# Uneven shares of tokens among the four cores of a batch, with one program for each place

## The edit

A batch item's cores own 1280, 1024, 896 and 896 tokens. Their K and V cover 1280, 2304, 2944 and 2944 tokens: the first two places compute no K or V of tokens that are not there. Each engine's stream holds three programs, and a core branches to its own by its index. In the first place the activations of 1280 tokens between the two FFN matrices do not fit in SBUF, so it goes through the FFN in two passes of 640 tokens and loads W1, W2 and Wo in each. The columns of a matmul follow the stretch: 428 or less for K, V and Q and 320 for W1 in the first place, 342, 512, 450 or 448 in the last ones.

In the last stage the output projection now runs weight block by weight block, as the second FFN matrix does, instead of output tile by output tile. The second stage's weights share one load order with the first's: six slots in the first place, the four main slots and up to four others elsewhere. In the first place the transposed kv has two buffers.

```diff
+class Part:
+    def __init__(self, name, own, stretches, passes, period, main_slots, early_slots):
...
+        self.kseg = [pieces(n + 2) for n in stretches]
+        self.vseg = [pieces(n) for n in stretches]
...
+        self.kvbuf = 2 if 2 * 256 * self.nblk <= KVT_BYTES // 2 else 1
+        self.fw = passes[0][1] // 2
+        self.nt = passes[0][1] // P
+        self.nout = 4 * self.nt * len(passes)
...
+PARTS = (
+    Part("a", 1280, (1280,), ((0, 640), (640, 640)), 118, 6, 0),
+    Part("b", 1024, (1280, 1024), ((0, 1024),), 184, 4, 2),
+    Part("c", 896, (1024, 1024, 896), ((0, 896),), 208, 4, 2),
+)
+PART_OF = (0, 1, 2, 2)
+STARTS = (0, 1280, 2304, 3200)
...
+                def main(it):
...
+                    for k in range(16):
+                        mm = t.matmul(bank(j % 4)[:, :n], wt[:, P * k:P * (k + 1)],
+                                      xnT[:, k, c0:c0 + n], start=(k == 0), stop=(k == 15))
+                    mm.then_inc(s_mm, 1)
...
-                    for tc in range(8):
-                        bk = bank((tc + 4) % 8)
-                        for k4 in range(4):
...
+                def second(p):
+                    for eo in range(4):
+                        for ch in range(20):
+                            i = 80 * p + 20 * eo + ch
+                            wt = block(("F2", i))
+                            if eo == 0 and ch < 16:
+                                t.wait_ge(s_ge, 2 * FC * p + 2 * (4 * ch + 4))
+                            elif eo == 0 and ch == 16:
+                                t.wait_ge(s_yl, 16 * (p + 1))
+                            for tc in range(q.nt):
+                                n = 4 * q.nt * p + q.nt * eo + tc
+                                bk = bank(out_tile(n)[3])
...
+                                for f in range(4):
+                                    r = 4 * ch + f
+                                    if ch < 16:
+                                        lhs = act_part(r, P * tc, P)
+                                    else:
+                                        lhs = yT[:, r - 64, P * tc:P * (tc + 1)]
+                                    mm = t.matmul(bk, lhs, wt[:, 512 * f:512 * (f + 1)],
+                                                  start=(r == 0), stop=(r == 79))
+                                if ch == 19:
+                                    mm.then_inc(s_o, 1)
+                            if ch < 19:
+                                mm.then_inc(s_k3, 1)
+                second(0)
+                for p in range(1, len(q.passes)):
+                    t.wait_ge(s_ob, 4 * q.nt * p - 4)
+                    for fc in range(FC * p, FC * (p + 1)):
+                        for th in range(2):
+                            main(("F1", fc, th))
+                    second(p)
...
+        def by_core(engine, k):
+            place = engine.partition_id() % CPB
+            with engine.If(place < 1):
+                parts[0][k](engine)
+            with engine.Else():
+                with engine.If(place < 2):
+                    parts[1][k](engine)
+                with engine.Else():
+                    parts[2][k](engine)
```

More of the change, by code:

```diff
@@ L64, with pieces, rows_of, third @@
[L64 to L67, removed]
+O_CONST = 207424
+O_KVT, KVT_BYTES = 0, 6144
+def pieces(n, top=512):
+    k = -(-n // top)
+    w = -(-n // k)
+    w += w % 2
+    return [(a, min(w, n - a)) for a in range(0, n, w)]
+def rows_of(n, top=512):
+    return [(a, min(top, n - a)) for a in range(0, n, top)]
+class Part:
+    def __init__(self, name, own, stretches, passes, period, main_slots, early_slots):
+        self.name, self.own, self.stretches, self.passes = name, own, stretches, passes
+        self.period = period
+        self.ns = len(stretches)
+        self.first = [sum(stretches[:t]) for t in range(self.ns)]
+        self.halo = self.first[-1]
+        self.owncol = self.halo + 2
+        self.cols = sum(stretches) + 2
+        self.ntile = sum(stretches) // P + 1
+        self.kseg = [pieces(n + 2) for n in stretches]
+        self.vseg = [pieces(n) for n in stretches]
+        self.nb = [-(-n // BLK) for n in stretches]
+        self.boff = [sum(self.nb[:t]) for t in range(self.ns)]
+        self.nblk = sum(self.nb)
+        self.zero = int(self.halo < KLEN)
+        self.nbx = self.nblk + self.zero
+        self.nwin = self.nbx - 1
+        self.nxw = self.nwin + self.zero
+        self.nown = -(-own // BLK)
+        self.b0 = self.nblk - self.nown
+        self.ntap = min(8, self.nblk)
+        self.pairs = []
+        for f in range(0, self.nown, 2):
+            n = min(2, self.nown - f)
+            b = self.b0 + f
+            if self.zero:
+                self.pairs.append((f, n, min(8, b + n), b + 1))
+            else:
+                self.pairs.append((f, n, 8, b - 1))
+        self.npair = len(self.pairs)
+        self.hsplit = rows_of(self.ntap * P)
+        self.bsplit = [(t, o, n) for t in range(self.ns) for o, n in rows_of(self.nb[t] * P)]
+        self.nh, self.nbf = len(self.hsplit), len(self.bsplit)
+        self.njobs = 4 * (self.nh + self.nbf)
+        self.kvbuf = 2 if 2 * 256 * self.nblk <= KVT_BYTES // 2 else 1
+        self.fw = passes[0][1] // 2
+        self.nt = passes[0][1] // P
+        self.nout = 4 * self.nt * len(passes)
+        self.lt = max(stretches)
+        self.o_xnt = O_KVT + KVT_BYTES
+        self.o_ring = self.o_xnt + 32 * self.cols
+        self.o_t = self.o_ring + 4096 * main_slots
+        self.tb = 2 * self.lt
+        self.o_pm = self.o_t + 12 * self.tb
+        self.pb = 512 * max(self.nb)
+        self.o_free = self.o_pm + 2 * self.pb
+        sizes = dict(b=512 * self.nbx, x=768 * self.nxw, hcd=1024 * self.ntap, hx=512 * self.ntap,
+                     h=512 * self.ntap + 256, hf=512 * self.ntap,
+                     prod=768 * max(n * nt for _, n, nt, _ in self.pairs), z=1024 * self.nown,
+                     qt=6 * own)
+        self.o_b = O_CONST - sum(sizes.values())
+        at = self.o_b
+        self.o = {}
+        for k, n in sizes.items():
+            self.o[k] = at
+            at += n
+        assert self.o_free <= self.o_b
+        self.main_slots, self.early_slots = main_slots, early_slots
+        self.slots = [self.o_ring + 4096 * i for i in range(main_slots)]
+        self.slots += [self.o["z"] + 4096 * i for i in range(early_slots)]
+        row = 2 * passes[0][1]
+        self.row = row
+        u = 4 * 4 * self.fw
+        if len(passes) > 1:
+            self.o_ln = self.o_free
+            self.nx, self.nxp = 0, 0
+            self.o_a = self.o_t
+            self.na = FC
+            self.o_u = self.o_a + FC * row
+            assert self.o_u + u <= self.o_b
+            self.o_y = self.o_b
+            self.o_xb = self.o_y + 32 * passes[0][1]
+            self.o_ob = self.o_xb + 6144
+            self.o_bob = self.o_ob + 6144
+            assert self.o_bob + 2048 <= O_CONST
+            self.slots3 = []
+        else:
+            self.o_ln = self.o_b
+            self.nx = 16 * (self.halo // own)
+            self.nxp = 4 if self.halo % own == 256 and own == 1024 else 0
+            self.o_u = self.o_t
+            self.o_a = self.o_u + u
+            self.na = (self.o_b - self.o_a) // row
+            self.na = min(self.na, FC - self.nx - self.nxp)
+            self.o_ac = self.o_b
+            at = self.o_ac + row * (FC - self.nx - self.nxp - self.na)
+            self.o_xb = at
+            at += 6144
+            self.o_ob = self.o_u
+            if u >= 8192:
+                self.o_bob = self.o_u + 6144
+            else:
+                self.o_bob = at
+                at += 2048
+            self.slots3 = [O_KVT]
+            while at + 4096 <= O_CONST and len(self.slots3) < 4:
+                self.slots3.append(at)
+                at += 4096
+        assert self.o_ln + 45568 <= (self.o["z"] if early_slots else O_CONST)
+        self.row_pm = self.nx + self.nxp + max(0, (self.o_pm - self.o_a) // row)
+        self.row_conv = FC if len(passes) > 1 else self.nx + self.nxp + self.na
+        self.order = make_order(self)
+    def third(self, e, t):
+        return LEAD * t + e if e < LEAD else self.ns * e + t
+    def spectrum_job(self, kind, c, h, r):
+        half = self.njobs // 2
+        return self.njobs * c + half * h + (self.nh * r if kind == "HF"
+                                            else 2 * self.nh + self.nbf * r)
+    def levels(self, jp):
+        m, out = self.pairs[jp][2], []
+        while m > 1:
+            half = -(-m // 2)
+            out.append((half, m - half))
+            m = half
+        return out
+    def products(self, c, h, jp):
+        each = [5 + 3 * len(self.levels(j)) for j in range(self.npair)]
+        return sum(each) * (2 * c + h) + sum(each[:jp])
@@ L129, in prepare_in_maps @@
         b = c // CPB
-        t0 = NOWN * (c % CPB)
-        slab = np.zeros((COLS, D), dtype=np.float32)
-        lo = t0 - OWN
```

(228 more changed lines are left out.)

659 lines of the change are left out of this document (332 added, 327 removed).

## The computation

```python
# B = 2, L = 4096, D = 2048, DFF = 8192, KLEN = 2048 (length of ssm_kernel)
xn = _layernorm(x, axis=-1)
q, k, v = (einsum('blh,eh->ble', xn, W) + b for W, b in ((Wq, bq), (Wk, bk), (Wv, bv)))
q = _dwconv(q, convq_w, convq_b)        # 3 taps, causal
k = _dwconv(k, convk_w, convk_b)
kv = k * v
y = irfft(rfft(kv, n=2*L) * rfft(ssm_kernel, n=2*L))[..., :L]   # causal, 2048 taps
y = (y + kv * D_skip) * q
h = einsum('bsd,fd->bsf', xn, W1)
a = gelu(clip(round(h / 0.1), -32768, 32767) * 0.1)
x = x + (einsum('blh,eh->ble', y, Wo) + bo) + einsum('bsf,df->bsd', a, W2)
```

## Where the time went without the edit

| what | value |
|---|---|
| time, median of 3 runs | 1955.22 us (1954.73 to 2027.79) |
| time of the profiled execution | 1953.82 us |
| span of its slowest core (core 3) | 1952.1 us |
| spans of its eight cores | 1947.9 to 1952.1 us |
| TensorE busy | 1903.0 us, 97% of the span |
| VectorE busy | 1036.8 us, 53% |
| ScalarE busy | 741.3 us, 38% |
| chain that ended last | TensorE 93% |
| granted TensorE clock, mean | 0.998 |
| moved by DMA | 188.55 MB; read from HBM 258.91 MB |

### Profiler output for the unedited kernel

How to read it: one execution, slowest core, us unless ns; L and a number is a source line. 1 busy time by engine, 2 the same in 40 slices (tenths; PEclk the granted TensorE clock), 3 DMA queues, 4 the chain that set the end, 5 groups by cost and what they waited for, 6 DMA issues and landing times.

```text
span 1952.1 us, 29345 instructions; the slowest of 8 cores (1947.9 to 1952.1 us)
## 1 busy us (share of the span) xinstructions
PE 1903.0 (97%) x10192; PEld 976.1 (50%) x10192; DVE 1036.8 (53%) x1928; ACT 741.3 (38%) x1428; POOL 128.9 (7%) x270
## 2 busy tenths in 40 slices
PE   3899999999999999999999999999999999999999
PEld 2555555555555555554444444444444444444444
DVE  7783587888888878888888883222100100101001
ACT  3565655665566565655545543333200000000000
POOL 4000000000000000000000000000100000000100
PEclk9999999999999999999999999999999999999999
DMA  8753334344443343336555544444774744744742
GB/s 233 211 169 62 63 65 77 72 77 77 71 78 62 66 80 55 61 74 118 88 96 89 98 80 76 76 74 85 135 168 81 154 84 97 146 76 109 135 75 70
DMA packets 148754, 188.55 MB, mean 97 GB/s; under 512 B 105858, under 2 KB 105986, under 8 KB 145538
## 3 DMA queue, kind: packets, MB, share of 16 engines
q0 software_dynamic: 30240, 110.02, 34.0%
q1 hardware_dynamic: 118372, 76.67, 15.4%
HBM read 258.91 MB, written 25.17 MB: 146 GB/s over the span
## 4 chain that ended last, share of the span: by engine, by line
PE 93%; DVE 2%; DMA 2%; issue 1%; ACT 1%; DVEq 0%; SPq 0%; ACTq 0%
PE ps L602 60%; PE ps L659 23%; PE ps L673 6%; PE ps L626 2%; DMA lnx<-x_slab 2%; PE ps L638 1%; PE ps L615 1%; DVE stat L804 1%; ACT xnT L715 0%; PE ps L584 0%; DVE lnn L820 0%; DVE prod L884 0%; ACT t L696 0%; DVE prod L890 0%; DVE stat L807 0%
## 5 line engine op out<-in xcount | busy, mean ns | idle before, releaser
L602 PE MATMUL ps<-xnT,w 128*128 128x512 bf16 (+1 forms) x6656 | 1252.7, 346 | 15.5 <-ACT xnT L715 14.5
L602 PEld LDWEIGHTS ps<-xnT,w 128*128 128x128 bf16 x6656 | 644.2, 97 | 596.6 <-issue 19.9
L937 DVE TENSOR_TENSOR ob<-ps,xb 128x512 f32<-128x512 f32 x32 | 22.1, 691 | 449.6 <-PE ps L673 449.6
L890 DVE TENSOR_TENSOR prod<-prod 128x1024 bf16<-128x1024 bf16 (+2 forms) x576 | 224.3, 467 | 0.0
L659 PE MATMUL ps<-r,xnT 128*128 128x512 bf16 x1024 | 221.7, 379 | 0.0
L659 PE MATMUL ps<-r,a 128*128 128x512 bf16 x1024 | 221.7, 379 | 0.0
L777 ACT ACTIVATE u<-ps,small 128x512 f32<-128x512 f32 x128 | 88.3, 691 | 213.2 <-PE ps L602 202.4
L659 PEld LDWEIGHTS ps<-r,a 128*128 128x128 bf16 x1024 | 100.2, 98 | 120.8
L659 PEld LDWEIGHTS ps<-r,xnT 128*128 128x128 bf16 x1024 | 100.2, 98 | 120.8
L884 DVE TENSOR_TENSOR prod<-xw,hx 128x2048 bf16<-128x2048 bf16 x128 | 150.7, 1220 | 0.0
L918 DVE TENSOR_SCALAR u<-u 128x512 f32<-128x512 f32 x128 | 54.7, 427 | 165.8 <-ACT u L777 165.8
(11 more groups left out here) (71 smaller groups left out, 1173.9 us busy)
## 6 DMA issues: line engine op xcount, KB each, us to landing
w<-w POOLq DMA_DIRECT2D x64, 512.0 KB, 5.7
r<-w POOLq DMA_DIRECT2D x64, 512.0 KB, 7.8
lnx<-x_slab SPq DMA_DIRECT2D x24, 1024.0 KB, 7.5
pm_sp<-pm SPq DMA_DIRECT2D x48, 256.0 KB, 3.0
hb<-hl POOLq DMA_DIRECT2D x16, 544.0 KB, 10.4
w<-wk POOLq DMA_DIRECT2D x16, 512.0 KB, 10.0
w<-wv POOLq DMA_DIRECT2D x16, 512.0 KB, 6.4
w<-wq POOLq DMA_DIRECT2D x16, 512.0 KB, 6.6
```

Of the source, the lines that this page charges most:

```text
L602: mm = t.matmul(bank(j % 4)[:, :n], wt[:, P * k:P * (k + 1)], xnT[:, k, c0:c0 + n], start=(k == 0), stop=(k == 15))
L890: v.tensor_add(p2[:, :, 0:half], p2[:, :, 0:half], p2[:, :, half:2 * half]).then_inc(s_pr, 1)
```

## A guess before measuring

TensorE on the core with most matmul work, the first place, bounds the kernel: 1752 us busy, 49 idle and some 8 for the end give about 1810; with 15 for late weights, 1825 us, 8 times in 10 between 1795 and 1890.

## On the chip

Change in run time: -4.6%.

The changed kernel takes 1864.97 us, median of 4 executions (1861.98 to 1868.99), against 1955.11 us before: ratio 0.9541, 95% interval 0.9517 to 0.9565. The forecast was 1825 us, 1795 to 1890. The profiled execution took 1861.98 us; its longest span is 1860.4 us, and it is that of core 1, the second place, not of the first. In each of the four executions the slowest core was one in the second place (core 1 or core 5). In some executions the four cores of one die run at a lower granted clock and take some per cent longer, whatever the kernel, and what is compared here leaves such cores out.

The account below looks back on a forecast made before the run.

Parts of the forecast that it names:

- K, V and Q: First place: 2304 matmuls of about 427 columns at 0.187 us each, 431 us.
- Pricing by columns: Matmuls counted per place and priced by column count, between 0.152 us (342 columns) and 0.222 us (512 columns).
- 1752 us of busy TensorE: First place: its matmul work in total, about 1752 us after 40 us off for overlapping groups.
- The 320-column matmuls of the first FFN matrix: First place: 4096 matmuls of 320 columns at about 0.14 us each, 570 us.
- the second with the output projection: First place, second FFN matrix and output projection: 3200 matmuls at 0.217 us, 693 us.
- spectra, inverses and transposes: First place: these come to about 98 us instead of 152.
- the groups overlapped: First place: matmul groups overlap in time, so 40 us is taken off their sum.
- Weights that come late: First place, FFN weights fetched twice: 15 us allowed for late blocks, DMA engines' share about 0.9.
- The way to 2150 us: First place: loads do not pack, 288 FFN blocks at 5.7 us take 1640 us; slower by over 2%: 0.04.
- the burst of output tiles: First place, end of the kernel: the last output tiles end in a burst, some 8 us.
- 1775, 1790 and 1790: Total times by the same count: second place about 1775 us, the last two places about 1790 us.
- the 49 us of before: First place: TensorE idle for 49 us, as in the kernel before.

## Review

### Why the prediction was right and where it failed

**What decided the time.** The kernel got 4.6% faster (1864.97 us) because no core has as much matmul work as before: the second place no longer computes K and V of tokens that are not there, and the last two places, which need their whole slab, own 896 tokens instead of 1024. On the core in the third place TensorE is busy for 1740.8 us instead of 1903.5, on the one in the second place, which now ends last, for 1739.8 instead of 1901.4. The shorter halo alone is worth nothing: with equal shares of 1024 tokens, and the first two cores still relieved of K and V, the kernel took 1968 us, although those two cores ended at 1777 and 1786 us. The time is the slowest core's, and the last two places were shortened only by moving tokens off them.

**Pricing by columns held, the total in part by luck.** The forecast counted matmuls and priced them between rows of the kernel before. For the first place it gave 1752 us of busy TensorE; the trace has 1758. The 320-column matmuls of the first FFN matrix took 573.8 us (570 forecast), the second with the output projection 689 us for the 3136 of 3200 that are in the trace (693). Two other terms were off and cancelled. With the output projection put back to tile by tile in the other places only, this place ran the same program and its trace lacks no matmul (1761 us busy): K, V and Q took 444 us (431 forecast), spectra, inverses and transposes 135 us (98), and the groups overlapped by 83 us (40).

**Weights that come late: nothing.** The forecast allowed 15 us for blocks needed every 4.3 us instead of 6.9, at a DMA share of about 0.9. TensorE did not wait for one weight block in the first place, and the share in that stage was 0.80 to 0.83 with TensorE 99.5% busy. The way to 2150 us, loads that do not pack, did not come about.

**The failed step: the last output tiles.** The forecast named the burst of output tiles and put it down as "some 8 us" at the very end of the first place. It allowed nothing for the bursts between one group and the next. At that one place the size was near: 14.7 us from the last matmul to the end, 3.4 before. But the burst comes four times, once per group of 512 output columns, and in the places whose 7 or 8 tiles share the 8 PSUM banks with the next group the three earlier ones stop TensorE: a bank comes free only when VectorE has added x to its tile and written the sum to an output buffer. With the output projection put back to tile by tile in places two to four, the second place went from 1860.4 to 1784.5 us: the burst had cost it 76 us, of which 44 us were waits for banks, 17 to 18 us matmuls at the lower clock behind those waits, and 13 us a longer end. The old kernel with nothing but the block order became 68 us slower (2025.69 us). The tiles end every 0.87 us (four matmuls) instead of every 3.5 us (sixteen), while a load of x into one of three buffers takes 5.7 us to land on that core. With those loads left out the waits fell from 22.3 to 0.9 us on the third place and from 44.3 to 20.0 us on the second, where the stores from three output buffers come next.

Between waits most matmuls ran at the lower of the two clocks, 1.2 GHz: four of them in 1.87 us, at a granted clock of 0.51, instead of 1.02. The Trainium skill, TensorE: Matmul & The Clock Gate, section HAM oscillation, describes matmul bursts between waits for data that start at the lower clock each time. The trace agrees in the main: in one such burst the four matmuls behind the first wait still ran at 1.00, and the next twelve, behind two more waits, at 0.50 to 0.51.

**Which core ends last, therefore, was wrong.** The first place was to set the time; with 5 tiles per group on 8 banks it has no bank wait, and the second place, forecast at 1775 us, overtook it at 1860.

**The late start of the later places was put at nothing.** The first matmul of the second place comes at 20.0 us and that of the third at 24.8, where the kernel before began at 9.5. With the burst out of the way these places took 1784.5, 1799.4 and 1807.6 us, against 1775, 1790 and 1790 in the forecast; the 9 to 18 us between are near this delay of 10 to 15 us, which no run took apart.

**The first place at 1852 us, not 1810.** Its busy time came out right; its idle time did not. The forecast kept the 49 us of before and added 8. The trace has 94.5 us, some 7 of them gaps where matmul records are missing: 33.1 us at the layer norm (28.6 before), 25.8 us in which inverses of the convolution wait for VectorE to empty their one bank, 8.4 us for spectra of the filter, 5.7 us where the second pass's first-matrix results queue on VectorE behind the first pass's last tiles, and 14.7 us after the last matmul. The loads of x have a part in the last two: with them left out the first place took 1837.3 us, the queue cost 2.7 us and the end 8.2 us. The wait of the inverses stayed at 24.4 us; that it comes from the single bank is read from the program and the trace and was not tested by a run. All this is why undoing the block order in the other places brought the kernel only to 1851.72 us: the first place stood right behind.

So the direction was right, and so was the price of the work in total. That 1865 us fell inside the stated range is partly luck: the core meant to set the time took 42 us more than its sum without the allowance for weights, another took 85 us more than its own, and both ended near 1855. The burst was too small (8 us, for 76 in the place that ended last), late weights too large (15 for 0), and the first place's idle time and the late starts were left as before.

### What to carry to other kernels

When work is shared unevenly, price every core from its first to its last instruction: shortening the slowest one helps only until the next one ends last. Here 76 us taken off the second place made the kernel 13 us faster. Keep the ends of accumulations apart, or look at what has to empty the banks: a loop order that finishes all PSUM tiles of a group at once made each tile wait for a round trip through three buffers, and its cost was the waits, the slow matmuls behind each wait and the longer end together. More buffers might have hidden it; no run tried that. A doubled weight stream need not make TensorE wait: in the first place it did not, at a DMA share of 0.83 with six buffers in the ring.

### What was not expected of the hardware

A core deeper in the branches starts later. In the changed kernel the first load of x is issued at 2.7 us in the first place, 6.3 in the second and 12.1 in the third; before, with no branch, at 1.07 us. With equal shares of tokens the first two places run the same program in two copies, which differ only in the branch that they stand in (SyncE's DMA queue on core 0 and on core 1):

```profile
2.71 0.36 SPq L667 DMA_DIRECT2D a_lnx<-x_slab  x1
```

```profile
5.86 4.52 SPq L667 DMA_DIRECT2D b_lnx<-x_slab  x1
```

Those two cores end at 1776.7 and 1786.4 us, and their first matmuls come at 11.4 and 19.9 us; the other batch item has the same gap, 1773.4 and 1783.1 us. The Trainium skill, Runtime: NRT & Kernel Launch, section Instruction fetch mechanics, states that a taken branch to a target that is not already loaded must fetch it by DMA first. The later starts agree with that; no run here separates the fetch from the reading of the core's index.
